# Causal attention and a routed expert layer: two blocks joined into one, with expert buffers laid over the attention's

## The edit

`attend` and `run_experts` become one function with one block. The expert weights, the raw buffers, the bias, the plan and the loaded rows take the memory of attention buffers that are no longer read. Four weights are loaded in the last batch once its last projections are made, three more behind its first loads of x, and the eighth after the last output projection. The first three weights are split within the last unit of attention, the next two in the closing part, the last three behind the routing. The plan is made behind the last destinations in the same instruction stream, its constants before the last scatters. The empty rows are written by eight plain transfers of the sync engine, whose addresses are read from the ends of the regions, in place of eight indirect ones of GpSimd. The bias is split as 16 rows and moved to 2 rows by a transfer, and its product uses 2 partitions in place of 128. A weight's high and low parts lie side by side by expert.

```diff
-        weight = sb("weight", [P, 2, EXPERTS * KT * D], F32R)
-        w_raw = sb("w_raw", [P, RAWS, KT * D])          # RAWS = 3
+        with nc.sbuf_tensor("weight", [P, EXPERTS, 2, KT * D], F32R) as weight:
+            pass                                         # the stacks, v and probs follow over it
+        got, y = rows[:, 0:RING, :], rows[:, RING:2 * RING, 0:D]
 # sync engine, last batch
                 send(b, 3)
+                if last:
+                    for i in range(2):
+                        wait_job(sp, b, proj_full, ("p", UNITS - 1, 2 + i))
+                    for e in range(RAWS):                # RAWS = 4
+                        load_expert(e)
                 scored(sp, b, GROUPS * 2)
                 sp.dma_start(q_st[WO_SET]..., w_vo[1]).then_inc(wo_in.sem, 16)
...
                 load_x(0)
                 load_x(1)
+                for e in range(RAWS, EXPERTS - 1) if last else ():
+                    load_expert(e)
                 for tb in range(2, ROWT):
                     wait_job(sp, b, proj_free, ("o", tb - 2))
                     load_x(tb)
...
+            wait_job(sp, BATCHES - 1, proj_full, ("o", ROWT - 1))
+            for i in range(2):
+                sp.dma_start(bias_raw[EXPERTS * i:EXPERTS * (i + 1), :], expert_b).then_inc(bias_in, 16)
+            load_expert(EXPERTS - 1)
+            sp.wait_ge(logits_done.sem, logits_done.at(BATCHES, 0))
+            sp.wait_ge(bias_low, 1)
+            sp.dma_start(bias.rearrange("a (e n) -> a e n", n=D).bitcast(F32), bias_parts.bitcast(F32)).then_inc(bias_in, 16)
+            sp.wait_ge(plan_consts, 1)
+            sp.wait_ge(region_ready, 1)
+            for e in range(EXPERTS):
+                hold(sp, held_sp)
+                row = sp.value_load(region_row[0:1, e:e + 1], min_val=0, max_val=SPARE - P)
+                sp.dma_start(dispatched[bass.ds(row, P), :], pad).then_inc(padded, 16)
+            sp.wait_ge(table_ready, 2)
+            sp.wait_ge(padded, EXPERTS * 16)
+            sp.wait_ge(scattered.sem, scattered.at(BATCHES, 0))
+            for t in range(GOT_AHEAD):
+                load_rows(slice(t, t + 1), t)
 # GpSimd
-            for e in range(EXPERTS):
-                nc.gpsimd.indirect_dma_start(
-                    out=dispatched, out_offset=bass.IndirectOffsetOnAxis(ap=tail_row[:, e:e + 1], axis=0),
-                    in_=pad[:, :], in_offset=None).then_inc(padded, 16)
                 if last:
+                    plan_constants(b)
                     for tb in range(ROWT):
                         scatter(b, tb)
...
-            pool.wait_ge(scattered.sem, scattered.at(BATCHES, 0))
 # ScalarE
+            def expert_high(e, half):
+                act.wait_ge(raw_in[e % RAWS], 16 * (e // RAWS + 1))
+                of = slice(KT * D // 2 * half, KT * D // 2 * (half + 1))
+                nc.scalar.activation(weight[:, e, HI, of], w_raw[:, e % RAWS, of], ACT.Copy).then_inc(high_done, 1)
...
                         if u == UNITS - 1:
+                            if last and j < 2 * IN_UNIT:             # IN_UNIT = 3
+                                expert_high(j // 2, j % 2)
                             for tb in HIGH_GROUP.get(j, ()):
                                 high_y(tb)
...
+                    if last and name in EXPERT_BEHIND:               # ("x", 1), ("x", 3)
+                        weighed(act, b, GROUPS * UNITS)
+                        for half in range(2):
+                            expert_high(IN_UNIT + EXPERT_BEHIND.index(name), half)
...
+            act.wait_ge(logits_done.sem, logits_done.at(BATCHES, 0))
+            for e in range(BY_CLOSING, EXPERTS):                     # 5, 6, 7
+                for half in range(2):
+                    expert_high(e, half)
 # VectorE
+            def expert_low(e):
+                dve.wait_ge(high_done, 2 * (e + 1))
+                nc.vector.tensor_tensor(weight[:, e, LO, :], w_raw[:, e % RAWS, :], weight[:, e, HI, :].bitcast(F32),
+                                        ALU.subtract).then_inc(low_done, 1)
...
+                        if u == UNITS - 1 and last and j in EXPERT_LOW_AT:   # {3: 0, 5: 1, 7: 2}
+                            expert_low(EXPERT_LOW_AT[j])
...
                 normalize(1)
+                if last:
+                    for e in range(IN_UNIT, BY_CLOSING):             # 3, 4
+                        expert_low(e)
...
+            dve.wait_ge(dest_ready.sem, dest_ready.at(BATCHES, 0))
+            nc.vector.tensor_copy(region_row[:, :], region_end[:, :]).then_inc(region_ready, 1)
+            ...                                                      # the plan, as before
+            for e in range(BY_CLOSING, EXPERTS):
+                expert_low(e)
 # TensorE
-            pe.wait_ge(consts, 1)
             pe.wait_ge(table_ready, 2)
             pe.wait_ge(got_in[0].sem, got_in[0].early(16))
-            turn(0, 0)
-            pe.wait_ge(bias_low, 2)
+            turn_rows(0, 0)
+            pe.wait_ge(bias_in, 48)
+            pe.wait_ge(plan_consts, 1)
```

More of the change, by code:

```diff
@@ L55 @@
 TILES = TOKENS // P + EXPERTS
+RING = 4
+RAWS = 4
+GOT_AHEAD = RING - 1
+STEPS = -(-TILES // RING) * RING
+TABLE = STEPS + GOT_AHEAD
 MM3 = ((HI, HI), (HI, LO), (LO, HI))
@@ L146, in _, with layer @@
                                         ALU.subtract).then_inc(x_low, 1)
-def attend(nc, region_end, xt, xt_raw, x_t, x_rows, router_w_t, router_b, w_qk_parts, w_vo, dispatched):
+def layer(nc, xt, xt_raw, w_raw, x_t, x_rows, router_w_t, router_b, w_qk_parts, w_vo, expert_w_t, expert_b, dispatched,
+          unread, out):
     with ExitStack() as ctx:
@@ L162, in signal @@
             return starting[-1]
+        region_end = sb("region_end", [P, EXPERTS])
+        with nc.sbuf_tensor("weight", [P, EXPERTS, 2, KT * D], F32R) as weight:
+            pass
+        stack = lambda name: sb(name, [P, 4, SEQ], F32R)
+        k_st, q_st = [None] * SETS, [None] * SETS
+        k_st[1] = stack("k_stack1")
+        q_st[2], k_st[2] = stack("q_stack2"), stack("k_stack2")
+        v = sb("v", [P, ROWT, D])
+        q_st[0], k_st[0] = stack("q_stack0"), stack("k_stack0")
+        q_st[1] = stack("q_stack1")
+        with nc.sbuf_tensor("last_weight", [P, 2 * KT * D], F32), nc.sbuf_tensor("bias", [2, EXPERTS * D], F32R) as bias:
+            pass
+        probs = sb("probs", [P, 4 * PROBS, BANK])
         w_qk = sb("w_qk", [P, 2, 2, KT, P], F32R)
-        q_st = [sb(f"q_stack{s}", [P, 4, SEQ], F32R) for s in range(SETS)]
-        k_st = [sb(f"k_stack{s}", [P, 4, SEQ], F32R) for s in range(SETS)]
-        v = sb("v", [P, ROWT, D])
         parts = sb("parts", [P, 2, 2, BANK], F32R)
-        probs = sb("probs", [P, 4 * PROBS, BANK])
         rows = sb("rows", [P, ROWT, ROW])
@@ L199, in attend, with part_of_plan @@
         dest = sb("dest", [P, ROWT], U32)
+        minus_row = sb("minus_row", [P, 1])
+        region_row = sb("region_row", [P, EXPERTS], I32)
+        bias_raw, bias_parts = sums[0:2 * EXPERTS, :], parts[0:2 * EXPERTS, 0, 1, :]
+        pick_bias = neg_max[0:2, :]
+        plan = xt_raw[:, :, :].rearrange("p k n -> p (k n)")
+        taken = 0
+        def part_of_plan(n):
+            nonlocal taken
+            taken += n
+            return plan[:, taken - n:taken]
+        pad, first = part_of_plan(ROW), part_of_plan(EXPERTS)
+        tile_rows, tile_no = part_of_plan(TOKENS // P), part_of_plan(TABLE)
+        expert, tile_start = part_of_plan(TABLE).bitcast(I32), part_of_plan(TABLE).bitcast(I32)
+        passed = part_of_plan(TABLE * EXPERTS).rearrange("p (t e) -> p t e", e=EXPERTS)
+        scaled = passed
+        room = part_of_plan(TOKENS // P * EXPERTS)
+        more = room.rearrange("p (e t) -> p e t", e=EXPERTS)
+        expert_f, start_f = room[:, 0:TABLE], room[:, TABLE:2 * TABLE]
+        work = room[:, 2 * TABLE:4 * TABLE].rearrange("p (i t) -> p i t", i=2)
+        count, tiles, end = small[:, 0, :], small[:, 1, :], small[:, 2, :]
+        got, y = rows[:, 0:RING, :], rows[:, RING:2 * RING, 0:D]
+        shift, home = token[:, 0:RING], dest[:, 0:RING]
         proj = [ctx.enter_context(nc.psum_tensor(f"proj{i}", [P, BANK], F32)) for i in range(2)]
@@ L277, in attend, with ring_signal @@
         dest_ready = signal("dest_ready", 1)
+        def ring_signal(name, per=RING, before=0, first=RING, dma=False):
+            starting.append(Signal(ctx, nc, name, per, 16 if dma else first, before))
+            return starting[-1]
+        raw_in = [sem(f"ew_in{i}") for i in range(RAWS)]
+        high_done = sem("ew_high")
+        low_done = sem("ew_low")
+        bias_in = sem("bias_in")
+        bias_high = sem("bias_high")
+        bias_low = sem("bias_low")
+        plan_consts = sem("plan_consts")
+        pool_step = sem("pool_step")
+        plan_step = sem("plan_step")
+        region_ready = sem("region_ready")
+        table_ready = sem("table_ready")
+        padded = sem("padded")
```

(188 more changed lines are left out.)

285 lines of the change are left out of this document (25 added, 260 removed).

## The program it belongs to

```python
def layer(x, W_Q, W_K, W_V, W_O, router_w, router_b, expert_w, expert_b):
    Q, K, V = heads(x @ W_Q.T), heads(x @ W_K.T), heads(x @ W_V.T)
    probs = softmax(where(causal, Q @ K.T / sqrt(32), -inf))
    x = layernorm(x + merge(probs @ V) @ W_O.T)
    p = softmax(x @ router_w.T + router_b)
    e = argmax(p)                                   # one expert for each token
    y = (x @ expert_w[e].T + expert_b[e]) * max(p)
    return layernorm(x + y)
```

## The kernel as it stood

| what | value |
|---|---|
| time, median of 3 runs (range) | 2505.62 us (2503.9 to 2508.15) |
| the profiled execution's own time | 2495.51 us |
| its span | 2493.7 us |
| mean granted TensorE clock | 0.982 |
| TensorE, VectorE, ScalarE, GpSimd busy | 92%, 59%, 41%, 35% of the span |
| one expert weight's high part on ScalarE, low part on VectorE | 1.91 us, 2.29 us |
| TensorE busy from 2170 to 2210 us, granted clock there | 0.00 us, 0.50 |
| the loop of tiles once it runs, one tile (twelve products, bias, turn) | about 3.5 us |

### Its profile

How to read it: one execution, slowest core, us unless ns; L and a number is a source line. 1 busy time by engine, 2 the same in 40 slices (tenths; PEclk the granted TensorE clock), 3 DMA queues, 4 the chain that set the end, 5 groups by cost and what they waited for, 6 DMA issues and landing times. The chain is left out here.

```text
span 2493.7 us, 41857 instructions
## 1 busy us (share of the span) xinstructions
PE 2304.9 (92%) x14080; PEld 1479.0 (59%) x14081; DVE 1459.7 (59%) x3931; ACT 1030.1 (41%) x2105; POOL 872.5 (35%) x1535
## 2 busy tenths in 40 slices
PE   1999999999999999999999999999999999529998
PEld 1754575557554765467546754575547554318886
DVE  2576366735664476537664677366735664356665
ACT  2245424552446234633454245424552445133333
POOL 2323324332423243333232332324332422236665
PEclk9999999999999999999999999999999999759999
DMA  8632244313531353225321643144313530164443
GB/s 296 168 82 85 68 127 137 111 60 100 164 102 65 89 173 83 94 70 177 81 93 50 164 113 95 65 121 142 114 57 96 154 94 6 55 208 149 150 144 121
DMA packets 130936, 282.07 MB, mean 113 GB/s; under 512 B 33027, under 2 KB 42243, under 8 KB 128453
## 3 DMA queue, kind: packets, MB, share of 16 engines
q1 hardware_dynamic: 100920, 208.62, 28.1%
q0 software_dynamic: 28304, 70.64, 9.5%
q10 hardware_dynamic: 1536, 0.53, 0.1%
HBM read 133.04 MB, written 47.53 MB: 72 GB/s over the span
## 5 line engine op out<-in xcount | busy, mean ns | idle before, releaser
L704 ACT ACTIVATE probs<-score 128x512 f32<-128x512 f32 (+3 forms) x1216 | 563.5, 493 | 539.0 <-PE score L1044 517.7
L579 POOL TENSOR_SCALAR_AFFINE_SELECT probs<-probs 128x256 f32<-128x256 f32 x512 | 215.1, 424 | 703.8 <-ACT probs L704 700.7
L794 DVE CUSTOM_DVE_ANT_0 maxp<-maxp,mask_qk 128x384 f32<-128x384 f32 (+3 forms) x696 | 323.4, 506 | 210.1 <-PE maxp L1032 208.5
L1044 PE MATMUL score<-q_stack,k_stack 97*128 97x512 f32 (+2 forms) x1216 | 425.2, 372 | 21.5 <-ACT probs L704 20.0
L975 PE MATMUL proj<-xt,w_qk 128*128 128x512 f32 x1284 | 362.4, 399 | 52.2 <-DMA w_qk<-w_qk_parts 51.2
L1064 PE MATMUL y_ps<-probs,v 128*32 128x512 f32 (+3 forms) x3072 | 327.3, 498 | 12.5 <-DVE rows L819 12.3
L1032 PE MATMUL maxp<-k_stack,q_stack 96*128 96x512 f32 (+2 forms) x1024 | 329.2, 365 | 8.8 <-DVE tile_max L789 4.4
L1064 PE MATMUL den_ps<-probs,ones_f 128*32 128x512 f32 (+3 forms) x3072 | 319.0, 486 | 0.0
L1044 PEld LDWEIGHTS score<-q_stack,k_stack 97*128 97x128 f32 x1216 | 224.5, 189 | 136.0 <-ACT probs L704 89.9
L975 PEld LDWEIGHTS proj<-xt,w_qk 128*128 128x128 f32 x1284 | 238.6, 191 | 107.5 <-DMA w_qk<-w_qk_parts 49.9
L1032 PEld LDWEIGHTS maxp<-k_stack,q_stack 96*128 96x128 f32 x1024 | 180.5, 188 | 134.1 <-DVE tile_max L794 44.7
(11 more groups left out here) (163 smaller groups left out, 2932.6 us busy)
## 6 DMA issues: line engine op xcount, KB each, us to landing
w_qk<-w_qk_parts SPq DMA_DIRECT2D x64, 512.0 KB, 3.8
q_stack<-w_vo_parts SPq DMA_DIRECT2D x16, 2048.0 KB, 8.5
q_stack<-parts SPq DMA_DIRECT2D x512, 64.0 KB
k_stack<-parts SPq DMA_DIRECT2D x512, 64.0 KB
got<-dispatched SPq DMA_DIRECT2D x75, 257.0 KB, 2.7
xt_raw<-x_t SPq DMA_DIRECT2D x32, 512.0 KB, 9.2
q_stack<-parts POOLq DMA_DIRECT2D x256, 64.0 KB, 2.3
k_stack<-parts POOLq DMA_DIRECT2D x256, 64.0 KB, 2.3
```

Of the source, the lines that this page charges most:

```text
L579: nc.gpsimd.affine_select(out=block, in_=block, compare_op=ALU.is_ge, fill=0.0, base=0, pattern=[[0, 2], [1, P]], channel_multiplier=-1)\
L704: nc.scalar.activation(probs[:, 4 * (n % PROBS) + h, c:BANK], score_bank(u, 4 * j + h)[:, c:BANK], ACT.Exp, scale=SCALE).then_inc(exp_done ...
L794: top = nc.vector.tensor_tensor_reduce(out=tile, in0=tile, in1=mask_qk[:, BANK - cols:BANK], scale=1.0, scalar=-3.0e38, op0=ALU.add, op1=A ...
L1044: nc.tensor.matmul(score_bank(u, i)[:, c0:BANK], k_st[u % SETS][0:3 * DH + 1, h, kb * P:(kb + 1) * P], q_st[u % SETS][0:3 * DH + 1, h, t * ...
```

## Measured

New time over old: 0.9958, so close to no change.

| | before | changed |
|---|---|---|
| median of 7 runs | 2505.62 us | 2495.24 us |
| range | 2502.3 to 2510.51 us | 2489.88 to 2498.97 us |
| ratio, 95% interval | | 0.9958 [0.9944, 0.9973] |

The change saves 10.4 us, some 7 to 14 us by the interval, where 43 us were forecast and 2449 us was the lower and 2475 us the upper end of the range. The profiled execution of the changed kernel has a span of 2496.5 us. The profiled execution of before (2495.51 us, span 2493.7 us) is some 10 us under the median of that kernel's timed runs, so whole spans aren't compared here; stretches are, from a marked instruction to another.

The account below looks back on a forecast made before the run. TensorE was taken to bound both stages at full clock, but not the serial seam between them. The terms -45 + 2 = -43 us gave 2462.5 us; predicted was 2462 us, range 2449 to 2475 us.

Parts of the forecast that it names:

- the seam: Serial stretch between attention and expert stage: first expert product near 2185.5 instead of 2230.70 us, 45 us earlier.
- the last batch: End of attention: held-up exponentials from added weight splits and 7 MB of weights on the queues may cost 2 us.
- the loop of tiles: Expert stage: the 72 tiles run at TensorE's pace, which the change leaves alone.
- the landing of the empty rows: In the seam: scatters and padding landed by about 2179 us, the first load 3 us later.
- The rival of new addresses and shared buffers: Follow-up's rival for the longer tile: with only 2 bias partitions, the kernel before keeps 3.46 us; no chance given.
- the slack of ScalarE: Last attention unit: exponentials waited 7.2 us for scores in one group, leaving room for six half splits.
- Nothing else moves: Whole kernel: no term beyond the seam's -45 us and the last batch's 2 us.
- The strongest way to the other side: Last unit: splits and queued loads stall it over 45 us, time near 2512 us; very unlikely, 0.01 for slower.

## Afterwards

### Why the prediction was wrong, point by point

The prediction had two terms: the seam between attention and expert stage shrinks by 45 us, the last batch pays 2 us. It forecast 2462 us; 2495.24 us was measured, against 2505.62 us. The main cause is an edit that the forecast put at nothing: the bias product on 2 partitions made the loop of tiles 24 us longer.

- **The seam: right.** It was to lose 45 us, with the plan under the scatters, the empty rows sent beside them and the weights ready. From the last destinations to the first expert product it was 67.0 us before and 23.5 us after, 43.5 us less. Only the landing of the empty rows was set too early (15.3 us behind the destinations; it came at 17.1 us, and the first load started at 17.8 us), as the sync engine took 1.5 us for each of the eight transfers. The plan, put at 8.5 us, took 8.7 us by the rows of before; that changes nothing.
- **The loop of tiles: the step that failed, and the main cause of the outcome.** The prediction said that the tiles run at TensorE's pace, which the change leaves alone. The change also cut the bias product from 128 partitions to 2, and with that a tile went from 3.46 to 3.81 us: 24 us over the loop, more than half of what the seam gave. That one edit alone, put into the kernel before, made it 25.4 us longer (2510.93 to 2536.32 us); taken back in the changed kernel, it brought 2471.68 us, 39.3 us under before. The product itself is no shorter (0.50 against 0.48 us). What changes is when weights are loaded: the load for the 2-partition product starts 0.17 us after the loads of the turn have ended, where the 128-partition one started before they ended, and the next load 0.43 us after it in place of 0.11 us. The Trainium skill says on its page "TensorE: Matmul & The Clock Gate", section "LDWEIGHTS (loading the stationary operand)", that a 32x128 weight load takes the same time as a 128x128 one; the trace agrees (0.18 us for 2x128, 0.19 us for 128x128), and so the smaller operand had nothing to give. The same page says under "Step-by-step: what each phase is for" that TensorE pulls weight loads ahead of running products when row groups don't conflict or the load goes to a background buffer; by the loads' starts this happened with 128 partitions (the first weight was loaded from 2300.30 us, 0.24 us before its product) and not on either side of the 2-partition load (the next load and its product both start at 2301.11 us). Which of the page's conditions failed, and which of the product's two narrowed operands matters, was not tried.
- **The rival of new addresses and shared buffers: not the cause.** Weights indexed in another layout, rows and products in other buffers, stayed in the run with 128 partitions, and its tile took 3.43 us.
- **The last batch: right in kind, too small.** 2 us were put down for held-up exponentials and 7 MB of loads. With the attention cut off behind its last scatter, the changed kernel took 2209.41 us and the kernel before 2199.54 us, 9.9 us more. In their traces, TensorE waits 1.5 us for a stack transfer that now shares the queues with four expert weights, and loses 2.2 us in the last unit, where the splits stand among the exponentials (with the loads and no splits, the wait for exponentials there is 0.2 us in place of 1.7 us); that is 3.7 us, near the 2 us. (The row that the prediction read for the slack of ScalarE has 7.2 us of idle time, of which 6.5 us wait for scores.) The larger part, 4.5 us, lies in the closing part, where the granted clock had fallen to 0.50 before the last transposes and logits in the one trace and not in the other. The forecast had no term for it. The timed runs fall in two groups in the same way: without any expert work the changed attention took 2199.58 us once, at a mean clock of 0.994, and 2202.88 to 2204.17 us three times, at 0.990 or 0.991. The fall also came early in the trace of a run with loads and no splits, in that of the kernel before with only its bias product changed, and, by the mean clock, in those three runs with neither splits nor loads. So it can't be laid on the splits; what decides it stays open.
- **"Nothing else moves": wrong**, by the two terms above. With them the sum is -43.5 + 24 + 9.9 = -9.6 us, and -10.4 us was measured. With the bias product back on 128 partitions, whose seam is 42.4 us and whose loop 2.1 us shorter than before, it is -42.4 - 2.1 + 9.9 = -34.6 us, and -39.3 us was measured (some 34 to 45 us by the interval). Both fit within the scatter of the runs; that the first fits within 1 us is luck.
- **The strongest way to the other side**, that splits and loads stall the last unit by over 45 us, did not come: that unit lost 2.2 us.

The gain was there. It was given back in the loop, by an edit of one operand that stood outside the part that the forecast was about.

### What to carry to other kernels

Cost every edit of a diff in the stage where it runs most often: 0.35 us in a loop of 72 tiles outweighs half of a 43.5 us seam. Here a matmul with 2 partitions was no cheaper than a full one, and among full ones it was dearer by 0.35 us, since its weight load and the next one started late; look at the starts of the weight loads, as TensorE itself shows busy all the time. To compare an early part of two kernels, cut both at the same instruction and time them, rather than set one profiled execution against another.

### What the runs showed of the hardware that was not expected

- A 2-partition product between 128-partition ones cost 0.34 us a tile in the changed kernel and 0.39 us in the kernel before (3.85 against 3.46 us).
- Two profiled executions of the same instructions differed by 9.1 us where the closing part's last transposes begin, and by 13.1 us at the last destinations: the kernel before, and the same kernel with the 2-partition bias product, whose attention is identical. In the trace of the first, no semaphore update of a TensorE product came 0.3 to 1.3 us after the product's end (0 of some 3570, up to the end of attention); in each of the other seven traces 59 to 67 did, nearly all within 2 us of the start of an indirect scatter of GpSimd. The page "NOTIFIC — the notification-queue block" of the Trainium skill, section 7.1, says that the pipeline which records events holds its producers back rather than lose a record; whether that lies behind the late updates no run here shows.
- The closing part of the attention ran in two ways, with the same 33 products in 5.50 us at a granted clock of 1.00 or in 8.70 us at 0.50.
- A plain transfer whose address comes from a register took the sync engine 1.5 us (eight in 12.00 us; 10.92 us in the changed kernel with its bias product back on 128 partitions). The issue itself is 0.33 us of that (median); the rest goes into loading the address from a buffer, 0.27 to 0.86 us (median 0.53), and working with it.
